# Fewer small VectorE operations in a graph attention, and a visit-minor layout of its masked scores

**Trace summary.** How to read it: one execution, slowest core, us unless ns; L and a number is a source line. 1 busy time by engine, 2 the same in 40 slices (tenths; PEclk the granted TensorE clock), 3 DMA queues, 4 the chain that set the end, 5 groups by cost and what they waited for, 6 DMA issues and landing times. The chain is left out here.

```text
span 4119.4 us, 75943 instructions
## 1 busy us (share of the span) xinstructions
PE 2898.5 (70%) x16134; PEld 1994.8 (48%) x16135; DVE 2361.4 (57%) x8937; ACT 1449.5 (35%) x3153; POOL 2420.2 (59%) x1836
## 2 busy tenths in 40 slices
PE   1637777777777776556778858887778777777752
PEld 1315555555555554432333326666666566665641
DVE  7149999999999998773221234444444444444422
ACT  0125555555555554331000004333333333333320
POOL 0067777777777776510000005888888888888880
PEclk9956565555655655658888768989899998999976
DMA  1354343343443436864332304555555555555543
GB/s 44 105 119 129 106 118 105 105 125 105 117 115 104 117 105 92 89 130 119 90 96 73 82 17 49 53 53 54 53 53 54 54 54 54 54 53 53 54 41 77
DMA packets 652000, 336.52 MB, mean 82 GB/s; under 512 B 436914, under 2 KB 612325, under 8 KB 650982
## 3 DMA queue, kind: packets, MB, share of 16 engines
q0 software_dynamic: 148736, 86.57, 22.5%
q1 hardware_dynamic: 485510, 141.98, 16.3%
q10 hardware_dynamic: 17568, 106.20, 6.4%
HBM read 156.42 MB, written 202.84 MB: 87 GB/s over the span
## 5 line engine op out<-in xcount | busy, mean ns | idle before, releaser
L1877 POOL DMA_INDIRECT sums<-el_rows,el_idx x816 | 1270.7, 1557 | 724.3 <-DVE el_rows L2091 475.8
L828 POOL DMA_INDIRECT at_hs<-table,at_rec_s x976 | 1141.7, 1170 | 425.1 <-issue 298.9
L966 PE MATMUL near_ps<-at_pair_hot,at_src_low_hot 128*128 128x425 f16 x976 | 484.5, 496 | 359.3 <-ACT at_count_s L864 257.2
L864 ACT CAST at_count_s<-near_ps 128x400 f16<-128x400 f32 x976 | 483.2, 495 | 634.9 <-PE near_ps L966 565.4
L2089 DVE CAST el_idx<-el_place 128x4 uint32<-128x4 f32 x204 | 35.3, 173 | 834.1 <-DMA sums<-el_rows,el_idx 810.8
L938 PEld LDWEIGHTS sums_ps<-at_hw,at_hit 128*128 128x128 f32 x1952 | 458.9, 330 | 18.4 <-issue 13.2
L938 PE MATMUL sums_ps<-at_hw,at_hit 128*128 128x66 f32 x1952 | 442.9, 408 | 8.7 <-DVE acc L1012 8.7
L966 PEld LDWEIGHTS near_ps<-at_pair_hot,at_src_low_hot 128*128 128x128 f16 x976 | 134.6, 138 | 527.1 <-ACT at_count_s L864 339.0
L2025 ACT ACTIVATE el_h<-el_h_ps,el_valid 128x128 f32<-128x128 f32 x816 | 233.2, 368 | 247.8 <-PE el_h_ps L1939 247.8
L1004 DVE TENSOR_SCALAR at_pair_hot<-iota_wide,at_rec_s 128x400 f16<-128x400 f16 x976 | 320.3, 330 | 0.0
L1893 PE MATMUL el_miss_t<-ident_b,el_miss 128*128 128x128 bf16 x816 | 85.2, 267 | 314.6 <-DVE el_miss L2063 314.5
(11 more groups left out here) (342 smaller groups left out, 4806.5 us busy)
## 6 DMA issues: line engine op xcount, KB each, us to landing
slots<-at_count_s ACTq DMA_DIRECT2D x122, 850.0 KB
chunk<-slots SPq DMA_DIRECT2D x464, 100.0 KB
el_rec<-attr SPq DMA_DIRECT2D x816, 32.0 KB
attr<-in_edge_attr SPq DMA_DIRECT2D x19, 1248.0 KB
at_rec_s<-meta SPq DMA_DIRECT2D x992, 3.5 KB
at_hs<-table,at_rec_s POOLq DMA_INDIRECT x976
el_pair<-meta SPq DMA_DIRECT2D x816, 1.0 KB
sums<-el_rows,el_idx POOLq DMA_INDIRECT x816
```

Of the source, the lines that this page charges most:

```text
L828: pool.indirect_dma_start(hs[:, s, u, :], None, k.table, bass.IndirectOffsetOnAxis(rec[:, s, u, 0:1].bitcast(U32), 0)).then_inc(gathered[s ...
L864: a.copy(count[:, (n.o + d) % 2, i, 0:AW], near[:, (n.o + d) % 2, 0:AW]).then_inc(count_ready, 1)
L966: pe.matmul(near[:, s, 0:SW], low_hot[:, s, i, :], pair_hot[:, s, i, :], start=False, stop=True, skip_group_check=(i > 0)).then_inc(near_r ...
L1877: pool.indirect_dma_start(k.sums_flat[a], bass.IndirectOffsetOnAxis(idx[:, j, a:a + 1], 0), rows[:, j, a, :], None, compute_op=ALU.add).th ...
```

**Old kernel.**

| what | value |
| --- | --- |
| median of three runs | 4125.45 us |
| profiled execution: its time, span of the trace | 4121.12 us, 4119.4 us |
| busy share of the span: TensorE, its weight loads, VectorE, ScalarE, GpSimd | 70, 48, 57, 35, 59% |
| attention's batches, about | 300 to 1810 us |
| 400 to 1400 us: VectorE's idle time ahead of the maximum of `masked` | 57.9 us in 14 waits, no engine named |
| one low one-hot (L1101), one `miss` comparison (L1092) | 1217 ns, 692 ns |
| one small operation of 8 columns on VectorE (starts about 100 ns apart) | 155 to 192 ns |
| one weight load of the sums (L938), of the picks (L924), of the scores' projection (L470, 16 columns moved) | 331, 106, 333 ns |
| one copy of a count to SBUF on ScalarE (L864) | 495 ns |

**Reference program.**

```python
def _gat_relation(x, src, dst, mask, N, Wr, a_src, a_dst, br):
    h = x @ Wr
    s = h @ a_src
    d = h @ a_dst
    e = jax.nn.leaky_relu(s[src] + d[dst], negative_slope=NEG_SLOPE)
    e = jnp.where(mask, e, -jnp.inf)
    m = jax.ops.segment_max(e, dst, num_segments=N)
    w = jnp.where(mask, jnp.exp(e - m[dst]), 0.0)
    denom = jax.ops.segment_sum(w, dst, num_segments=N)
    alpha = w / denom[dst]
    msg = alpha[:, None] * h[src]
    return jax.ops.segment_sum(msg, dst, num_segments=N) + br
```

**Modification.** The bf16 splitting goes: before, the destination score and the running maximum were each split into three bf16 parts, moved by one bf16 matmul a visit (six columns) and added up again by a reduction. Now `hit_t` and `pick` are float32, and a matmul moves two columns; ScalarE copies the destination score into `pick`, VectorE writes the maximum there directly. The two key computations become one. `far` and `low_hot` are laid out with the visit innermost, so that VectorE writes and compares in order, and TensorE (scores, counts) and ScalarE (hits) read at a stride of eight elements. The running maximum carries its start inside the scan, and four small tables ahead of the loop go. The core of the diff:

```diff
@@ -511,8 +509,11 @@
             for a in range(2):
                 step(v.tensor_scalar(visit_hot[:, a, :], group_b[0:100, :], hundred[0:100, a:a + 1], None, ALU.is_equal))
 
-            step(v.tensor_tensor(k.fresh[:], group_b[:], prev_b[:], ALU.not_equal))
-            step(v.tensor_scalar(k.fresh[:], k.fresh[:], -BIG, None, ALU.mult))
+            fresh = k.fresh[:, :, 1:B + 1]
+            v.memset(k.fresh[:, :, 0:1], 0.0).then_inc(ones_ready, 1)
+            step(v.tensor_tensor(fresh, group_b[:].rearrange("p (n u) -> p n u", u=B),
+                                 prev_b[:].rearrange("p (n u) -> p n u", u=B), ALU.not_equal))
+            step(v.tensor_scalar(fresh, fresh, -BIG, None, ALU.mult))
             step(v.tensor_copy(k.group_v[:], group_b[:]))
             step(v.tensor_scalar(k.tile_base[:], tile_f[:], float(P), None, ALU.mult))
             dve.wait_ge(by_visit_ready, 1)
@@ -520,10 +521,6 @@
             dve.wait_ge(by_visit_copied, 1)
             v.tensor_tensor(k.self_v[:], v_ps[:, 0:2, :].rearrange("p i c -> p (i c)"), k.dst_v[:],
                             ALU.add).then_inc(by_visit_copied, 1)
-            step(v.tensor_copy(k.dst_parts[:, 0], k.dst_v[:]))
-            step(v.tensor_tensor(dst_rest[:], k.dst_v[:], k.dst_parts[:, 0], ALU.subtract))
-            step(v.tensor_copy(k.dst_parts[:, 1], dst_rest[:]))
-            step(v.tensor_tensor(k.dst_parts[:, 2], dst_rest[:], k.dst_parts[:, 1], ALU.subtract))
             dve.wait_ge(by_visit_copied, 2)
 
 def group_records(nc, k):
@@ -718,22 +715,18 @@
 
         rec = sb("rec_s", [P, RING, B, MW])
         hs = sb("hs", [P, RING, B, TW])
-        key = sb("key", [P, 2, B], F16)
-        low = sb("low_at", [P, 2, B])
+        key = sb("key", [P, 2, 2, B], F16)
         miss = sb("miss", [P, 2, P, B], F16)
-        far = sb("far", [P, 2, B, P])
-        low_hot = sb("src_low_hot", [P, 2, B, P], F16)
+        far = sb("far", [P, 2, P, B])
+        low_hot = sb("src_low_hot", [P, 2, P, B], F16)
         pair_hot = sb("pair_hot", [P, 2, B, SW], F16)
         count = sb("count_s", [P, 2, B + 1, SW], F16)
         hit = sb("hit", [P, 2, B, P])
-        hit_t = sb("hit_t", [P, 2, B, P], BF16)
-        top = sb("top", [P, 2, B])
+        hit_t = sb("hit_t", [P, 2, B, P])
+        top = sb("top", [P, 2, B + 1])
         run = sb("run", [P, 2, B + 1])
         old = sb("old", [P, 2, B])
-        best = sb("best", [P, 2, B])
-        best_rest = sb("best_rest", [P, 2, B])
-        pick = sb("pick", [P, 2, 6, B], BF16)
-        drawn = sb("drawn", [P, 2, B, 2])
+        pick = sb("pick", [P, 2, B, 2])
         lrelu_old = sb("lrelu_old", [P, 2, B])
         fade_in = sb("fade_in", [P, 2, B])
         fade = sb("fade", [P, 3, B])
@@ -749,18 +742,16 @@
         rec_loaded = [sem(f"rec_loaded{s}") for s in range(RING)]
         gathered = [sem(f"gathered{s}") for s in range(RING)]
         best_step, fade_step, zed_step, key_step = sem("best_step"), sem("fade_step"), sem("zed_step"), sem("key_step")
-        parts_step = sem("parts_step")
         hot_ready, far_ready, masked_ready, top_ready = (sem("hot_ready"), sem("far_ready"), sem("masked_ready"),
                                                             sem("top_ready"))
         hit_ready, hit_t_ready, fade_asked, fade_ready = (sem("hit_ready"), sem("hit_t_ready"), sem("fade_asked"),
                                                           sem("fade_ready"))
-        pick_ready, picked_ready, zed_taken, weight_asked = (sem("pick_ready"), sem("picked_ready"), sem("zed_taken"),
-                                                             sem("weight_asked"))
+        pick_ready, picked_ready, weight_asked = sem("pick_ready"), sem("picked_ready"), sem("weight_asked")
         weight_ready, hw_ready, sums_ready, acc_step = (sem("weight_ready"), sem("hw_ready"), sem("sums_ready"),
                                                         sem("acc_step"))
         near_ready, count_ready, count_written = (sem("near_ready"), sem("count_ready"),
                                                   [sem("count_written0"), sem("count_written1")])
-        deg_added = sem("deg_added")
+        deg_added, dst_copied = sem("deg_added"), sem("dst_copied")
         iota_ready, run_start, passed = sem("iota_ready"), sem("run_start"), sem("passed")
         acc_loaded, sums_zeroed, rec_written = sem("acc_loaded"), sem("sums_zeroed"), sem("records_written")
         iota_high = sb("iota_high", [P, NT])
@@ -841,8 +832,10 @@
 
                 s, half = (n.o + d) % 2, slice(4 * h, 4 * h + 4)
                 act.wait_ge(masked_ready, n(2, 2 * d + h + 1))
-                if h == 0 and n.after(2 - d):
-                    act.wait_ge(picked_ready, n(1, d - 1))
+                if h == 0:
+                    if n.after(2 - d):
+                        act.wait_ge(picked_ready, n(1, d - 1))
+                    a.copy(pick[:, s, :, 0], k.dst_v[:, bass.ds(n(B, d * B), B)]).then_inc(dst_copied, 1)
                 a.activation(hit_t[:, s, half], masked[:, half], ACT.Identity, bias=k.ones_f[:, 0:1],
                              scale=1.0 / BIG).then_inc(hit_t_ready, 1)
 
@@ -853,7 +846,7 @@
                     act.wait_ge(far_ready, n(1, 1))
                     if n.after(2):
                         act.wait_ge(sums_ready, n(1, -1))
-                a.activation(hit[:, s, half], far[:, s, half], ACT.Identity, bias=k.ones_f[:, 0:1],
+                a.activation(hit[:, s, half], far[:, s, :, half].rearrange("p j u -> p u j"), ACT.Identity, bias=k.ones_f[:, 0:1],
                              scale=1.0 / BIG).then_inc(hit_ready, 1)
 
             def keep(n, d, i):
@@ -908,7 +901,7 @@
                     if n.after(1 - d):
                         pe.wait_ge(top_ready, n(1, d))
                 for u in range(4 * h, 4 * h + 4):
-                    t = pe.transpose(masked[:, u, :], far[:, (n.o + d) % 2, u, :], k.ident[:])
+                    t = pe.transpose(masked[:, u, :], far[:, (n.o + d) % 2, :, u], k.ident[:])
                 t.then_inc(masked_ready, 1)
 
             def picks(n, h):
@@ -916,12 +909,13 @@
                 s = n.o % 2
                 if h == 0:
                     pe.wait_ge(pick_ready, n(1, 1))
+                    pe.wait_ge(dst_copied, n(1, 1))
                     pe.wait_ge(hit_t_ready, n(2, 2))
                     if n.after(1):
 
-                        pe.wait_ge(zed_taken, n(1))
+                        pe.wait_ge(zed_step, n(3))
                 for u in range(4 * h, 4 * h + 4):
-                    m = pe.matmul(picked[:, 6 * u:6 * u + 6], hit_t[:, s, u, :], pick[:, s, :, u], start=True, stop=True)
+                    m = pe.matmul(picked[:, 2 * u:2 * u + 2], hit_t[:, s, u, :], pick[:, s, u, :], start=True, stop=True)
                 if h == 1:
                     m.then_inc(picked_ready, 1)
 
@@ -963,7 +957,7 @@
                 if i:
 
                     pe.wait_ge(count_ready, n(B, d * B + i))
-                pe.matmul(near[:, s, 0:SW], low_hot[:, s, i, :], pair_hot[:, s, i, :], start=False,
+                pe.matmul(near[:, s, 0:SW], low_hot[:, s, :, i], pair_hot[:, s, i, :], start=False,
                           stop=True, skip_group_check=(i > 0)).then_inc(near_ready, 1)
 
             def step(n):
@@ -1002,7 +996,7 @@
             def pairs(n, d, u):
 
                 return v.tensor_scalar(pair_hot[:, (n.o + d) % 2, u, 0:AW], k.iota_wide[:],
-                                       rec[:, (n.o + d) % RING, u, 5:6], None, ALU.is_equal)
+                                       rec[:, (n.o + d) % RING, u, 1:2], None, ALU.is_equal)
 
             def update(groups, n, d, u):
 
@@ -1018,88 +1012,75 @@
                 s, w = n.o % 2, (n.o + 1) % 2
                 vis = bass.ds(n(B), B) if here else None
                 if here:
+                    fresh = k.fresh[:, bass.ds(n(1), 1), :].rearrange("p a u -> p (a u)")
+                    best = pick[:, s, :, 1]
+                if back:
+                    drawn = picked[:, 0:2 * B].rearrange("p (u w) -> p u w", w=2)
+                if here:
                     dve.wait_ge(masked_ready, n(2, 2))
                     dve.wait_ge(hit_t_ready, n(2, 2))
-                    v.tensor_reduce(top[:, s], masked[:], AX, ALU.max).then_inc(top_ready, 1)
-                    v.tensor_copy(pick[:, s, 0:3], k.dst_parts[:, :, vis]).then_inc(best_step, 1)
+                    v.tensor_reduce(top[:, s, 1:B + 1], masked[:], AX, ALU.max).then_inc(top_ready, 1)
                 if n.has(1):
                     q = (n.o + 1) % RING
                     dve.wait_ge(gathered[q], (n.round(1) + 1) * (16 * B))
-                    dve.wait_ge(key_step, n(3, 6))
+                    dve.wait_ge(key_step, n(2, 4))
                     if n.after(1):
                         dve.wait_ge(hit_ready, n(2))
```

(96 more changed lines are left out.)

**After the run.** The edit cost 2.0% of the run time.

The changed kernel takes 4206.29 us (median of 8 runs, 4196.0 to 4210.8), the kernel before 4124.46 us over 8 runs: ratio 1.0195, 95% interval 1.0179 to 1.0211. That is 82 us, or 0.67 us for each of 122 batches. The forecast was 4187 us, slower.

What follows compares the result with a forecast made beforehand. VectorE looked like the bound before; after, TensorE's queue sets the pace: 12.4 - 0.35 + 1.7 = 13.75 us a batch at most. Part comes back, leaving +0.5 us times 122 batches, +61 us: 4187 us, range 4020 to 4290.

Steps and rivals of the forecast that it cites:

- VectorE's relief: Attention batch on VectorE: eight small operations go, low one-hot and masked scores get cheaper; 1.3 to 2.0 us a batch off.
- VectorE was the bound, and TensorE had almost no room: Attention, 400 to 1400 us: VectorE busy 932 of 1000 us; TensorE's count matmul waited for it only 0.35 us a batch.
- Float32 picks add 1.6 us a batch at low clock, as two columns cost what 66 do: TensorE's queue between count matmuls: four picks go from 1.14 us to the 1.96 us of float32 sums, about 1.6 us a batch.
- The masked scores' operation gains 0 to 0.7 us from an operand in order: VectorE's masked scores, 1.96 us a batch, lose a strided operand and so gain 0 to 0.7 us.
- The low one-hot: VectorE's low one-hot falls from 1.22 us towards 0.69 us, a gain of 0.5 us a batch.
- What reads at a stride now costs nothing: Strided reads by TensorE and ScalarE in the attention: the prediction gave them no term.
- The sum: +0.5 us a batch, 4187 us: Whole attention: at most 13.75 us a batch, part comes back; +0.5 us times 122 batches is +61 us, 4187 us.
- VectorE's hidden wait: VectorE's idle time at turns of the loop, 0.7 us a batch, hides behind TensorE's queue and comes back.
- The strongest way to the other side: Float32 picks cost hardly more than bf16, VectorE stays the bound: 1.3 us times 122 off, about 3970 us; faster 0.27.

**Why the prediction was right, and where a step of it failed.**

**Outcome and main cause.** The change made the kernel 82 us slower (4124.5 to 4206.3 us, ratio 1.0195). It turned the bound of the attention from VectorE to TensorE's queue and ScalarE's copies in it. Two costs did it, each taken away alone: the picks' matmuls in float32 cost 109 us in the changed kernel (4096.9 us with one-hot and picked numbers in bf16), and the visit-minor layout of the masked scores cost 80 us (4126.5 us with that layout alone undone). The kernel before took 4116.4 us beside these two runs, 8 us less than beside the changed kernel; by the ratios to it the two costs are 96 and 69 us. With bf16 picks and the old layout together the kernel took 4005.8 us, so the relief of VectorE was real and worth about 111 us against the 4117.1 us of the kernel before in that comparison (this kernel rounds the scores to one bf16 part, and so prices the matmuls only). The two costs hardly depend on each other: 109 us for the picks with the new layout and 121 with the old, 80 us for the layout with float32 picks and 91 with bf16 ones. But they depend on VectorE's relief: in the kernel before, float32 picks alone added 12.6 us (4129.0 against 4116.4 us).

**VectorE was the bound, and TensorE had almost no room.** Right of VectorE, wrong of TensorE's room. The prediction read 932 us of busy VectorE in 1000 us, and a wait of only 0.35 us a batch of TensorE's count matmul for VectorE. But the same matmuls waited 140.6 us, 1.76 us a batch, for ScalarE's copies, and with float32 picks alone in that kernel these waits fell to 55.5 us: the longer picks filled them in part. In most of its batches (52 of 79) the clock was full for a part, too, and the kernel took only 12.6 us more. After the change VectorE was busy for 805 us and waited for ScalarE and TensorE, 2.4 us a batch.

**Float32 picks add 1.6 us a batch at low clock, as two columns cost what 66 do.** Right for batches at low clock. It was taken from four float32 sums between two count matmuls, 1.96 us, against 1.14 us for four bf16 picks. The changed kernel's two distances with picks are 2.00 and 1.90 us: together 1.62 us more. The 1.14 us were mostly the chain of the counts (count matmul, ScalarE's copy of it, next count matmul) and not the picks: four bf16 picks took 0.30 us, and the count matmul waited 0.49 us for the copy. A visit's weight loads went from one of 106 ns to two of 292 ns, and its matmul from one pass to two; which of the two sets the pace was not tried. The Trainium skill, TensorE: Matmul & The Clock Gate, section on weight-path perf modes, says that fast weight load is on for 128 weights whose type is not FP32; 106 ns in bf16 and 292 ns in float32 agree with that.

**The masked scores' operation gains 0 to 0.7 us from an operand in order.** Failed, on the harmless side: it took 2102 ns after 1963. The source scores are now the operand that is read at a stride; that this is the reason was not tried. The low one-hot did what was said (1217 to 683 ns). Neither mattered, since VectorE was no longer the bound.

**What reads at a stride now costs nothing: the step that failed.** The prediction put no term for it. ScalarE's conversion of half a batch of masked scores to hits, read at a step of 32 bytes, rose from 724 to 1242 ns. It stands in ScalarE's queue ahead of a count's copy, and the next count matmul waits for that copy: the distance between the two count matmuls rose from 1.21 to 1.45 us at low clock, and in batches in which the clock was full for a part, where TensorE alone would be faster, the whole batch took 12.18 us instead of 11.39. That term is 80 us with the masked scores laid out as before, and 91 us with the low one-hot laid out as before too (by the ratios 69 and 80 us); the intervals of these two runs overlap. The Trainium skill, SBUF — State Buffer, in the section Door 1: The DMA port swizzle, says that SBUF has 16-byte lines and that four float32 elements are as far as one can stride for free; the step here is eight, and the rise of ScalarE's time by 0.52 us agrees. TensorE's transposes, at the same step, agree with it hardly: 228 ns a weight load after 221.

**The sum: +0.5 us a batch, 4187 us.** The measured batch is 0.66 us longer (12.50 to 13.16 us). It came near by luck, as two errors cancel. The low-clock batch was forecast at 13.75 us less 0.7 for VectorE's hidden wait, 13.05 us, and measured 13.55; without the layout it was 13.24. But in batches with a burst of full clock the picks added nothing beyond VectorE's old bound: 11.39 us without the layout, after 11.54. So picks and VectorE's relief together are worth +10 us (4126.5 against 4116.4 us in the same comparison), and -1 us with the low one-hot laid out as before too (4115.5 us), not the +61 us forecast; the layout's 80 to 91 us filled the gap.

**The strongest way to the other side.** It was told as 3970 us, if float32 picks cost hardly more than bf16 ones. With bf16 picks and the old layout of the masked scores the kernel took 4005.8 us, 111 us less than the kernel before beside it, where some 155 us were told: VectorE's relief alone was over-rated by about 44 us. In that kernel TensorE's count matmuls wait 151 us in 1000 for ScalarE's copies, and VectorE is busy for 911, so the chain of counts takes part in the pace; which of the two sets it was not tried.

**What stays open.** How far the lower clock is itself a cost. The batches with a burst, in which the granted clock rose from half to full for a part, are 22 of 75 in the changed kernel, 28 of 79 with the old layout of the masked scores, 56 of 79 before. At the share of 28 in 79 the changed kernel's mean would be 13.06 us instead of 13.16, by its own medians, so most of what the layout costs (12.63 us with the old one) is in longer batches. At the share of before, 56 in 79, it would be 12.58 us, against the 12.50 us of the kernel before: so most of the 0.66 us between the two kernels goes with the fewer bursts. The float32 picks show the same: against bf16 ones they lengthen a batch at low clock by 1.2 us (12.35 to 13.55) and one with a burst by nothing (12.16 and 12.18). That they cost 96 to 109 us in all is measured; how they share it between work and clock is not, as no run held the clock and changed the work. These shares are those of one execution each, and they vary: over its ten runs the kernel with the old layout had a mean clock of 0.729 to 0.744 and took 4103 to 4147 us.

**What to carry to other kernels.**

When an operation is moved off the busiest engine, look at what the next engine's queue pays per instruction: here four float32 matmuls of two columns took as long as four of 66 (1.90 to 2.00 us and 1.96 us between count matmuls), and three bf16 parts in six columns were the cheap form. Before a tile's layout is turned for its writer, count its readers and ask which of them stands in a chain: here VectorE gained nothing from it, and ScalarE's reader, between two copies that TensorE waits for, lost 0.5 us. In a kernel with two engines near the bound, price a change on both, and at both clocks.

**What the hardware showed that was not expected.**

- The granted clock did not follow TensorE's busy time alone. In 1000 us of the attention it was 0.60 at 731 us busy (before) and 0.62 at 784 (bf16 picks and the old layout of the masked scores), 0.59 at 855 (before, with float32 picks), 0.54 at 890 (changed), and 0.51 at 904 (the sums' weights strided too). The Trainium skill, TensorE: Matmul & The Clock Gate, section What's actually happening, says that activity releases the throttle; here the busiest kernels had the lowest clock. TensorE is also busy for longer where its clock is lower (a count matmul took 0.56 us at the lower and 0.35 us at the full clock), so these figures do not say which drives which.
- ScalarE's activation of 128x512 float32 took 724 ns in order and 1242 ns at a step of eight elements.
- Strided float32 weights cost TensorE 7 ns a load for transposes, and for the sums 0.15 us in four tiles (1.96 to 2.11 us), where the matmuls grew from 408 to 427 ns and the loads from 334 to 336; strided float16 weights of the counts 31 ns a load in the mean (177 to 208).
